# A convolution-attention block with a mixture of experts: bias rows in two fp32r parts, summed weight halves, padded expert rows, new orders

## The chip, the cores and the metric

The kernel runs on all 8 cores of one Trainium2 chip, each with one image of the batch of eight. The metric is the device time of one execution in microseconds, that of the slowest core. Before the change it was 95.85 us, the median of 3 runs (95.45 to 96.18).

## What is computed

Each image `x` has 256 channels and 1024 positions ("tokens"). First comes a linear attention with 8 heads of 32 channels on the channel-normalised image, with a residual; then a layer norm over each token's channels and a gated mixture of 8 experts, again with a residual.

```python
n = ln_c(x)                                # mean and variance over the 256 channels
Q, K = elu(wq n + bq) + 1, elu(wk n + bk) + 1
V = (wv n + bv) / L
KV = einsum('bhld,bhlv->bhdv', K, V)
Z = 1 / (einsum('bhld,bhd->bhl', Q, K.sum(-2)) + 1e-6)
x = x + wo (einsum(Q, KV, Z) * L) + bo
t = ln_t(tokens(x))
g = softmax(t @ W_gate + b_gate) - 0.25 * sigmoid(t @ W_thr + b_thr)
w = where(g >= 0, g, 0); w = w / w.sum(-1)
x = x + sum_e w[e] * (t @ W_exp[e] + b_exp[e])
```

## The kernel before

The 1024 tokens are 8 tiles of 128; two tiles are a pair, and the loads of the image (`x_in`, channels on partitions), of the tokens (`x_tok`, tokens on partitions) and the key and query stages go by pairs. The program is written by hand in Bass: each engine has its own list of calls at the end of its block, and that list is its order; engines wait for each other by semaphores alone. SyncE's queue issues the loads in the order of its list.

**Head.** TensorE (PE) begins with `warm_up`, 4 fp32 products whose result nothing reads. `spread_biases` copies a bias row to 128 partitions: `b_pad` is a tile of 97 partitions, zero but for the last, which the ScalarE queue loads from `b_rows`; a product with a tile of ones puts the sum over partitions, that row, into every partition of PSUM. Once for the 512 columns of the key and query biases, once for the 265 of the output bias, gate and threshold. `weight_means(n)` multiplies both halves (`k` = 0 and 1, 128 channels each) of the key weights (n = 0) or the query weights (n = 1) by a matrix of -1/256, to subtract the mean over channels; VectorE's `weights_in(n)` adds that to the weights. Then `project_keys(p)`, 4 products of 256 columns for each pair.

**Middle.** VectorE (DVE) takes token statistics (`input_stats(p)`), POOL turns them into scale and shift (`scale_input`), VectorE applies scale and bias to the projections in PSUM (`keys_out`, `queries_in`), ScalarE (ACT) takes the exponential, VectorE the map to `elu + 1` (`keys_map`, `queries_map`). `add_keys(p)` on TensorE multiplies keys with normalised tokens. ScalarE's `products_out` copies the result (`xk`) out of PSUM; `sum_keys` writes to the same bank and so waits for that copy. `form_kv`, `value_bias`, `form_mix` and `turn_queries` finish the attention's matrices.

**Experts.** All expert weights stand in one tile of three kinds, `we_raw` (as loaded), `we_hi` (its fp32r part, by ScalarE) and `we_lo` (the rest, by VectorE and POOL). A row has 10 columns of gate, threshold and one zero, then 8 times 256 columns. A product of tokens with weights is three fp32r products (high by high, high by low, low by high) for each of the two halves: `weight_columns`. `gate(t)` takes the first 266 columns (gate and expert 0), `experts(t, n)` the next 512 each, and 256 for the last. `step(s)` on each engine is the body for one tile. An fp32 product appears as two records for each instruction in the trace, an fp32r product as one.

Of the kernel before, what the change touches and what calls it, by code (L numbers as in the profile page):

```python
# [12 lines left out]
P = 128  # L13
# [6 lines left out]
E = 8  # L20
# [6 lines left out]
WC = GC + E * C  # L27
# [5 lines left out]
WARM_UP = 4  # L33
B_COLS = 3 * C + E + 1
B_ROW = 96
# [3 lines left out]
GROUPS = [slice(0, GC + 2 * C)] + [slice(GC + 2 * g * C, GC + 2 * (g + 1) * C) for g in (1, 2, 3)]  # L39
# [21 lines left out]
def build(nc, x_cm, x_tm, wk, wq, wv, wo, b_rows, b_value, w_gated, b_exp, out):  # L61
    ctx = ExitStack()
    with ctx:
        def sb(name, shape, dt=F32):
            return ctx.enter_context(nc.sbuf_tensor(name, shape, dt))
# [4 lines left out]
        def sem(name):  # L70
            return ctx.enter_context(nc.semaphore(name))
# [12 lines left out]
        kq_w = [sb(n, [P, K2, C]) for n in ("k_w", "q_w")]  # L84
        wv_t = sb("wv_t", [P, K2, C])
# [3 lines left out]
        b_pad = sb("b_pad", [B_ROW + 1, B_COLS])  # L89
        b_kq1 = sb("b_kq1", [P, 2 * C])  # L90
        b_og = sb("b_og", [P, C + E + 1])
# [97 lines left out]
        w_mean_done, w_set_in = sem("w_mean_done"), sem("w_set_in")  # L189
# [35 lines left out]
        @block.sync  # L225
        def _(sp):
            def load_image(p):
                sp.dma_start(x_in[:, p].rearrange("p k l -> p (k l)"), x_cm[p]).then_inc(cm_loaded[p], 16)

            def load_tokens(p):  # L230
                sp.dma_start(x_tok[:, pair(p)].rearrange("p t c -> p (t c)"), x_tm[p]).then_inc(tm_loaded[p], 16)

            def load_experts(g):
                at = GROUPS[g]
                width = at.stop - at.start
                sp.dma_start(we_raw[:, :, at], w_gated[:, 2 * at.start:2 * at.stop].rearrange("p (k c) -> p k c", c=width)
                             ).then_inc(ld_e[g], 16)

            def load_projection(n, m):
                sp.dma_start(wkq_t[:, n], m).then_inc(ld_w[n], 16)  # L240

            load_projection(0, wk)
            load_image(0)
            load_tokens(0)
            load_image(1)
            load_tokens(1)
            load_image(2)
            load_tokens(2)
            load_image(3)
            load_projection(1, wq)  # L250
            load_tokens(3)
            load_experts(0)
            sp.dma_start(wo_raw[:, :, :], wo).then_inc(ld_wo, 16)
            load_experts(1)
            sp.dma_start(wv_t[:, :, :], wv).then_inc(ld_wv, 16)
            sp.dma_start(be_raw[:, :], b_exp).then_inc(ld_be, 16)
            load_experts(2)
            load_experts(3)
            for t in range(TILES - 1):
                sp.wait_ge(y_set, t + 1)  # L260
                sp.dma_start(out[t], y[:, t]).then_inc(y_stored, 16)
            sp.wait_ge(last_step, len(LAST))
            sp.dma_start(out[TILES - 1], y[:, TILES - 1]).then_inc(y_stored, 16)
            sp.wait_ge(y_stored, 16 * TILES)

        @block.gpsimd
        def _(gp):
            gp.memset(b_pad[0:B_ROW, :], 0.0).then_inc(pad_set, 1)
# [44 lines left out]
            def experts_low(n):  # L313
                k, cols = PIECES[n][0], GROUPS[PIECES[n][1]]
                gp.wait_ge(we_hi_set, n + 1)
                gp.tensor_tensor(we_lo[:, k, cols], we_raw[:, k, cols], f32(we_hi[:, k, cols]),  # L316
                                 ALU.subtract).then_inc(we_lo_gp, 1)
# [77 lines left out]
            scale_input(0)  # L395
            scale_input(1)
            scale_input(2)
            add_bias(0)
# [5 lines left out]
            gp.wait_ge(qz_dve, 1)  # L404
            experts_low(6)
            dot_queries(1)
            experts_low(7)
            scale_tokens(0)
            scale_queries(1)
            scale_tokens(1)  # L410
            add_bias(1)
            dot_queries(2)
            for s in range(TILES):
                step(s)

        @block.scalar
        def _(act):
            act.dma_start(b_pad[B_ROW:B_ROW + 1, :], b_rows).then_inc(ld_b, 16)
            act.dma_start(b_v[:, :], b_value).then_inc(ld_bv, 16)

# [4 lines left out]
            def other_biases():  # L425
                act.wait_ge(bias_spread, 2)
                act.activation(b_og[:, :], p_bog[:, 0:C + E + 1], ACT.Copy).then_inc(bias_set, 1)
# [124 lines left out]

            projection_biases()
# [7 lines left out]
            experts_high(0)  # L561
            normalise(3)
            keys_exp(3)
            experts_high(1)
            experts_high(2)
            output_bias()
# [4 lines left out]
            key_sums_out()  # L571
            experts_high(4)
            experts_high(5)
            experts_high(6)
            queries_exp(1)
            queries_out(0)
            mix_out()
            experts_high(7)
            queries_exp(2)
            biases_high()  # L580
            token_power(0)
            tokens_high(0)
            token_power(1)
            gate_exp(0)
            queries_exp(3)
# [4 lines left out]
        def _(dve):  # L590
            def weights_in(n):
                dve.wait_ge(w_mean_done, n + 1)
                for k in range(K2):
                    dve.tensor_tensor(kq_w[n][:, k], turn_banks[n][:, 0:C], wkq_t[:, n, k], ALU.add).then_inc(w_set_in, 1)
# [20 lines left out]
            def input_means():  # L615
                dve.wait_ge(bo_mean_set, 1)
                dve.wait_ge(stats1_set, TILES)
                dve.tensor_scalar(mean1[:, :], stats1[:, :, 0], bo_mean[:, :], None, ALU.add).then_inc(mean1_set, 1)

# [187 lines left out]
            dve.memset(ones[:, :], 1.0).then_inc(ones_set, 1)  # L807
            weights_in(0)
# [4 lines left out]
            input_stats(2)  # L813
            keys_out(1)
            keys_out(2)
            input_stats(3)
            keys_map(1)
            weights_in(1)
            keys_map(2)
            keys_out(3)  # L820
            keys_map(3)
            queries_in(0)
            experts_low(0)
            queries_map(0)
            experts_low(1)
            experts_low(2)
            experts_low(3)
            input_means()
            dot_queries(0)
            denominator_sums(0)  # L830
            invert_denominators(0)
            scale_queries(0)
            mask_kv()
            queries_in(1)
            queries_map(1)
            queries_in(2)
            residual(0)
            queries_map(2)
            experts_low(4)
            tokens_low(0)  # L840
            denominator_sums(1)
            invert_denominators(1)
            experts_low(5)
            queries_in(3)
            residual(1)
            gate_logits(0)
            for s in range(TILES - 2):
                step(s)
# [4 lines left out]
        def _(pe):  # L853
# [15 lines left out]
            def spread_biases(to, at):  # L869
                pe.wait_ge(ones_set, 2)  # L870
                pe.wait_ge(pad_set, 1)
                pe.wait_ge(ld_b, 16)
                pe.matmul(to[:, 0:at.stop - at.start], ones[0:B_ROW + 1, :], b_pad[:, at], start=True, stop=True).then_inc(bias_spread, 1)  # L873

            def weight_means(n):
                pe.wait_ge(ld_w[n], 16)
                product(turn_banks[n][:, 0:C], [(cen_n[:, :], wkq_t[:, n, k]) for k in range(K2)]).then_inc(w_mean_done, 1)
# [104 lines left out]
            def gate(t):  # L982
                if t == 0:
                    split_ready(0)
                    pe.wait_ge(mix_set, K2)
                pe.wait_ge(n2_hi_set, t + 1)
                need(pe, acc_step, ACCS * (t - 1) + 1)
                need(pe, w_set, t)
                weight_columns(t, p_g[:, 0:GC + C], 0, GC + C).then_inc(gated, 1)
# [16 lines left out]
            def experts(t, n):  # L1006
                if t == 0:
                    split_ready(min(n + 1, 3))
                bank_free(t, n)
                width = 2 * C if n < 3 else C  # L1010
                weight_columns(t, expert_bank(t, n)[:, 0:width], GC + (2 * n + 1) * C, width).then_inc(experts_done, 1)
# [49 lines left out]
            def last_step_of_all():  # L1061
                s = TILES - 1
                experts(s, 0)
                turn_weights_out(s)
                expert_biases(s - 1)
                bank_free(s, 1)
                weight_columns(s, expert_bank(s, 1)[:, :], GC + 3 * C, 2 * C, expert_biases).then_inc(experts_done, 1)
                bank_free(s, 2)
                weight_columns(s, expert_columns(s, 5), GC + 5 * C, C).then_inc(experts_done, 1)
                weight_columns(s, p_sixth, GC + 6 * C, C).then_inc(experts_done, 1)  # L1070
                experts(s, 3)

            pe.wait_ge(ones_set, 1)
            warm_up(WARM_UP)
            spread_biases(p_bkq, slice(0, 2 * C))
            weight_means(0)
# [3 lines left out]
            project_keys(2)  # L1080
            project_keys(3)
            weight_means(1)
            add_keys(0)
# [4 lines left out]
            project_queries(1, 1)  # L1088
            sum_keys()
            project_queries(1, 1, 1)  # L1090
            form_kv()
            value_bias()
            project_queries(2)
            turn_queries(0)
            form_mix()
# [63 lines left out]
```

## Time and profile before

| | |
|---|---|
| median of 3 runs | 95.85 us |
| the profiled execution | 95.75 us |
| its span on the slowest core (core 3) | 93.6 us |
| spans of the 8 cores | 92.5 to 93.6 us |
| TensorE (PE) busy | 89.6 us, 96% |
| VectorE (DVE) busy | 67.6 us, 72% |
| POOL busy | 57.8 us, 62% |
| ScalarE (ACT) busy | 43.5 us, 47% |
| bytes moved | 6.49 MB |

The page and the views are of the slowest core unless another is named. "PEld" is TensorE's loading of weights, which overlaps its products. A busy time is the sum of durations, which overlap on a pipelined engine; where one operation follows another without a wait, the difference of their starts is what it costs.

### The profile page before, as it was taken

The page shows a single profiled execution, that of the slowest core. Times are in us where ns is not written, and L with a number is a line of the kernel's source. Part 1 is how long each engine was busy: PE and PEld are TensorE (multiplying, and loading weights), DVE is VectorE, ACT ScalarE, POOL GpSimd, SP SyncE. Part 2 cuts the span into 40 slices and gives each one's busy share as a digit, 9 for nine tenths or more (in the row PEclk, how much of TensorE's full clock was granted, in tenths as well). Part 3 has the DMA queues.
Part 4 walks back from the last instruction along what each step waited for, and adds up shares of the span by engine and source line. Part 5 has one row for each costly group of instructions (what it writes and reads, how often), then busy time and mean ns, then how long its engine had stood idle before and what let it go on. Part 6 is the DMA issues. An engine that isn't in the chain of part 4 may idle for free.

```text
span 93.6 us, 1665 instructions; the slowest of 8 cores (92.5 to 93.6 us)
## 1 busy us (share of the span) xinstructions
PE 89.6 (96%) x460; PEld 75.9 (81%) x460; DVE 67.6 (72%) x225; ACT 43.5 (47%) x129; POOL 57.8 (62%) x117
## 2 busy tenths in 40 slices
PE   5999999999999999999999999999999999999980
PEld 5567888888788888888878889789789889888870
DVE  1006797949778689899798869785767677699790
ACT  3121269699581970750744173254282352572200
POOL 6401479889005496594479999789919638549610
PEclk9999999999999999999999999999999999999998
DMA  0979999992000000000000100101000100101011
GB/s 1 347 136 273 309 251 255 317 323 78 0 7 4 0 0 0 0 7 0 0 7 0 56 0 0 56 4 56 7 0 0 56 0 16 40 0 54 2 56 56
DMA packets 4091, 6.49 MB, mean 69 GB/s; under 512 B 402, under 2 KB 1523, under 8 KB 4084
## 3 DMA queue, kind: packets, MB, share of 16 engines
q1 hardware_dynamic: 4080, 6.40, 22.9%
q8 instruction: 3, 0.05, 0.2%
q14 instruction: 4, 0.03, 0.1%
q10 hardware_dynamic: 4, 0.00, 0.1%
HBM read 5.36 MB, written 1.05 MB: 68 GB/s over the span
## 4 chain that ended last, share of the span: by engine, by line
PE 94%; DMA 3%; DVE 1%; issue 0%; DVEq 0%
PE bank L856 73%; PE bank L905 7%; PE bank L873 3%; DMA b_pad<-in_b_rows 3%; PE bank L947 2%; PE bank L964 2%; PE bank L1031 1%; PE bank L888 1%; PE bank L920 1%; PE bank L935 1%; PE bank L1019 1%; PE bank L927 1%; PE bank L913 1%; DVE y L790 1%; PE bank L1022 0%
## 5 line engine op out<-in xcount | busy, mean ns | idle before, releaser
L856 PE MATMUL bank<-we_hi,n_hi 128*128 128x512 f32 (+2 forms) x82 | 24.0, 374 | 0.0
L856 PE MATMUL bank<-we_hi,n_lo 128*128 128x512 f32 (+2 forms) x82 | 21.9, 348 | 0.0
L856 PE MATMUL bank<-we_lo,n_hi 128*128 128x512 f32 (+2 forms) x82 | 21.7, 345 | 0.0
L856 PEld LDWEIGHTS bank<-we_lo,n_hi 128*128 128x128 f32 x82 | 14.3, 189 | 2.0
L856 PEld LDWEIGHTS bank<-we_hi,n_lo 128*128 128x128 f32 x82 | 14.2, 189 | 2.0 <-DVE n_lo L693 0.2
L740 DVE SCALAR_TENSOR_TENSOR acc<-bank,w_scale,acc 128x256 f32<-128x256 f32 x28 | 13.5, 482 | 2.6 <-PE bank L856 2.3
L856 PEld LDWEIGHTS bank<-we_hi,n_hi 128*128 128x128 f32 x82 | 13.5, 189 | 1.6 <-DVE we_lo L604 0.2
L492 ACT ACTIVATE square<-x 128x256 f32<-128x256 f32 x8 | 3.3, 418 | 14.9 <-DVE x L687 14.8
L366 POOL TENSOR_TENSOR triple<-bias_sum,b_term 128x256 f32<-128x256 f32 x7 | 5.1, 732 | 5.8 <-ACT b_term L530 5.8
L856 PE MATMUL bank<-mix,q_turn 128*128 128x258 f32 x32 | 8.3, 380 | 0.0
L856 PE MATMUL bank<-q_w,x_in 128*128 128x256 f32 x32 | 8.0, 382 | 0.0
L905 PE MATMUL bank<-k_o,n 128*128 128x256 f32 x32 | 7.2, 379 | 0.0
L497 ACT ACTIVATE n_hi<-bank 128x256 fp32r<-128x256 f32 x8 | 3.1, 384 | 8.8 <-PE bank L964 8.7
L856 PEld LDWEIGHTS bank<-mix,q_turn 128*128 128x128 f32 x32 | 5.9, 189 | 1.1
L905 PEld LDWEIGHTS bank<-k_o,n 128*128 128x128 f32 x32 | 6.1, 190 | 0.8
L856 PEld LDWEIGHTS bank<-q_w,x_in 128*128 128x128 f32 x32 | 6.0, 190 | 0.9
L856 PE MATMUL bank<-k_w,x_in 128*128 128x256 f32 x28 | 6.2, 379 | 0.0
L316 POOL TENSOR_TENSOR we_lo<-we_raw,we_hi 128x512 fp32r<-128x512 f32 x2 | 2.6, 1290 | 5.8 <-DVE qz L670 5.8
L856 PEld LDWEIGHTS bank<-k_w,x_in 128*128 128x128 f32 x28 | 5.3, 190 | 0.7
L371 POOL TENSOR_TENSOR y<-acc,triple 128x256 f32<-128x256 f32 x7 | 5.2, 739 | 1.0
L310 POOL TENSOR_TENSOR x_res<-x_tok,b_og 128x512 f32<-128x512 f32 x4 | 5.1, 1286 | 0.0
L360 POOL TENSOR_TENSOR bias_sum<-pair_sum,scaled 128x256 f32<-128x256 f32 x7 | 5.1, 735 | 0.0
(119 smaller groups left out, 181.9 us busy)
## 6 DMA issues: line engine op xcount, KB each, us to landing
we_raw<-in_w_gated SPq DMA_DIRECT2D x3, 512.0 KB, 12.1
x_in<-in_x_cm SPq DMA_DIRECT2D x4, 256.0 KB, 7.0
x_tok<-in_x_tm SPq DMA_DIRECT2D x4, 256.0 KB, 7.2
out_x<-y SPq DMA_DIRECT2D x8, 128.0 KB, 1.7
we_raw<-in_w_gated SPq DMA_DIRECT2D x1, 522.0 KB, 10.6
wkq_t<-in_wk SPq DMA_DIRECT2D x1, 256.0 KB, 3.3
wkq_t<-in_wq SPq DMA_DIRECT2D x1, 256.0 KB, 8.1
wo_raw<-in_wo SPq DMA_DIRECT2D x1, 256.0 KB, 10.5
```

The source lines that it names most:

```text
L310: gp.tensor_tensor(x_res[:, pair(p)], x_tok[:, pair(p)], b_o.unsqueeze(1).to_broadcast([P, 2, C]), ALU.add).then_inc(x_res_set, 1)
L316: gp.tensor_tensor(we_lo[:, k, cols], we_raw[:, k, cols], f32(we_hi[:, k, cols]), ALU.subtract).then_inc(we_lo_gp, 1)
L360: gp.tensor_tensor(bias_sum[:, :], pair_sum[:, :], scaled7[:, t % 2], ALU.add).then_inc(bias_sum_set, 1)
L366: gp.tensor_tensor(triple[:, :], bias_sum[:, :], b_term[:, t % 2], ALU.add).then_inc(triple_set, 1)
L371: gp.tensor_tensor(y[:, t], acc[:, t % 2], triple[:, :], ALU.add).then_inc(y_set, 1)
L492: act.activation(square[:, :], x2[:, i], ACT.Square, accum_out=power[:, i:i + 1]).then_inc(power_set, 1)
L497: act.activation(flat(n2_hi[:, t % 2]), p_tn[:, 0:C], ACT.Copy).then_inc(n2_hi_set, 1)
L740: dve.scalar_tensor_tensor(acc[:, i], psum, w_scale[:, i, e:e + 1], acc[:, i] if base is None else base, ALU.mult, ALU.add).then_inc(acc_s ...
L856: m = pe.matmul(to, a, b, start=first and n == 0, stop=last and n == len(terms) - 1)
L873: pe.matmul(to[:, 0:at.stop - at.start], ones[0:B_ROW + 1, :], b_pad[:, at], start=True, stop=True).then_inc(bias_spread, 1)
L905: last = pe.matmul(p_xk[:, c * C:(c + 1) * C], n1[:, t, half(c)], k_o[:, t], start=t == 0 and c == 0, stop=t == TILES - 1, skip_group_chec ...
L947: last = pe.transpose(p_tq[:, (i * K2 + k) * P:(i * K2 + k + 1) * P], qz[:, p % 2, i, half(k)], ident[:, :])
```

## The change

The bias row is now loaded twice, to partition 32 and to partition 0 of a tile of 33 partitions; ScalarE rounds the whole tile to fp32r (`biases_split`), and VectorE writes into partition 32 what that rounding left (`row_biases_low`). One fp32r product with ones then adds the two parts. The second copy waits for the zeroing of the tile. VectorE adds the two halves of the key and query weights (`weight_pairs`), and `weight_means` is one product. Each expert row has 6 zero columns ahead, so that the gate begins at column 6 and expert 0 at column 16; a row has 2064 columns, where it had 2058. The warm-up has 7 products. The lists of all engines and of the loads are new.

```diff
-B_COLS = 3 * C + E + 1
-B_ROW = 96
+PAD = 6
+EC = PAD + GC
+WC = EC + E * C
-WARM_UP = 4
+WARM_UP = 7
+B_COLS = 3 * C + E + 2
+B_LOW = 32
+B_ROWS = B_LOW + 1
...
-            act.dma_start(b_pad[B_ROW:B_ROW + 1, :], b_rows).then_inc(ld_b, 16)
+            act.dma_start(b_pad[B_LOW:B_ROWS, :], b_rows).then_inc(ld_b, 16)
+            act.wait_ge(pad_set, 1)
+            act.dma_start(b_pad[0:1, :], b_rows).then_inc(ld_b, 16)
...
+            def biases_split():
+                act.wait_ge(ld_b, 32)
+                act.activation(b_parts[:, :], b_pad[:, :], ACT.Copy).then_inc(b_high_set, 1)
...
+            def weight_pairs(n):
+                dve.wait_ge(ld_w[n], 16)
+                dve.tensor_tensor(w_pair[:, n], wkq_t[:, n, 0], wkq_t[:, n, 1], ALU.add).then_inc(w_pair_set, 1)
...
+            def row_biases_low():
+                dve.wait_ge(b_high_set, 1)
+                dve.tensor_tensor(b_parts[B_LOW:B_ROWS, :], b_pad[B_LOW:B_ROWS, :], f32(b_parts[B_LOW:B_ROWS, :]),
+                                  ALU.subtract).then_inc(b_low_set, 1)
...
-                pe.matmul(to[:, 0:at.stop - at.start], ones[0:B_ROW + 1, :], b_pad[:, at], start=True, stop=True).then_inc(bias_spread, 1)
+                pe.wait_ge(ones_r_set, 1)
+                pe.wait_ge(b_low_set, 1)
+                pe.matmul(to[:, 0:at.stop - at.start], ones_r[:, :], b_parts[:, at], start=True, stop=True).then_inc(bias_spread, 1)
...
-                product(turn_banks[n][:, 0:C], [(cen_n[:, :], wkq_t[:, n, k]) for k in range(K2)]).then_inc(w_mean_done, 1)
+                pe.wait_ge(w_pair_set, n + 1)
+                pe.matmul(turn_banks[n][:, 0:C], cen_n[:, :], w_pair[:, n], start=True, stop=True).then_inc(w_mean_done, 1)
...
-                weight_columns(t, p_g[:, 0:GC + C], 0, GC + C).then_inc(gated, 1)
+                weight_columns(t, p_g[:, 0:GC + C], PAD, GC + C).then_inc(gated, 1)
...
-                weight_columns(t, expert_bank(t, n)[:, 0:width], GC + (2 * n + 1) * C, width).then_inc(experts_done, 1)
+                weight_columns(t, expert_bank(t, n)[:, 0:width], EC + (2 * n + 1) * C, width).then_inc(experts_done, 1)
...
             load_image(1)
+            load_image(2)
             load_tokens(1)
-            load_image(2)
             load_tokens(2)
+            load_projection(1, wq)
             load_image(3)
-            load_projection(1, wq)
...
-            sp.dma_start(wv_t[:, :, :], wv).then_inc(ld_wv, 16)
...
             load_experts(3)
+            sp.dma_start(wv_t[:, :, :], wv).then_inc(ld_wv, 16)
...
             scale_input(0)
+            add_bias(0)
             scale_input(1)
             scale_input(2)
-            add_bias(0)
```

The lists of TensorE, VectorE and ScalarE, where they differ most. TensorE before, from the warm-up to the key sum (`cen_n` is the matrix of -1/256, `wkq_t` the raw weights, `k_o` the keys, `k_fold` their sum):

```order
L867 MATMUL bank<-cen_n 128x128 x4
L873 MATMUL bank<-b_pad,ones 128x512
L856 MATMUL bank<-wkq_t,cen_n 128x256 x2
L873 MATMUL bank<-b_pad,ones 128x265
L888 MATMUL bank<-k_w,x_in 128x256 x2
L856 MATMUL bank<-k_w,x_in 128x256 x14
L856 MATMUL bank<-wkq_t,cen_n 128x256 x2
L905 MATMUL bank<-k_o,n 128x256 x8
L856 MATMUL bank<-q_w,x_in 128x256 x4
L905 MATMUL bank<-k_o,n 128x256 x8
L856 MATMUL bank<-q_w,x_in 128x256 x2
L913 MATMUL bank<-k_fold,ones 128x256
```

TensorE of the change over the same stretch, behind its seven warm-up products:

```order
L904 MATMUL bank<-w_pair,cen_n 128x256
L900 MATMUL bank<-b_parts,ones_r 128x512
L900 MATMUL bank<-b_parts,ones_r 128x266
L915 MATMUL bank<-k_w,x_in 128x256 x2
L884 MATMUL bank<-k_w,x_in 128x256 x10
L932 MATMUL bank<-k_o,n 128x256 x4
L904 MATMUL bank<-w_pair,cen_n 128x256
L884 MATMUL bank<-k_w,x_in 128x256 x4
L932 MATMUL bank<-k_o,n 128x256 x4
L884 MATMUL bank<-q_w,x_in 128x256 x4
L932 MATMUL bank<-k_o,n 128x256 x8
L884 MATMUL bank<-q_w,x_in 128x256 x4
```

The mean product stands ahead of both spreads, one instruction where there were two; the first `add_keys` and the query mean stand ahead of the last pair of keys; all of the second pair's queries stand ahead of the key sum.

VectorE before, from the key weights to the query weights (`sums` and `stats` are the token statistics, the `bank<-bank,rstd,b_kq` row is `keys_out`, two instructions for each pair):

```order
L594 TENSOR_TENSOR k_w<-bank,wkq_t 128x256 x2
L610 BN_STATS sums<-x_tok 128x6 x2
L613 BN_AGGR stats<-sums 128x2 x2
L627 SCALAR_TENSOR_TENSOR bank<-bank,rstd,b_kq 128x256 x2
L610 BN_STATS sums<-x_tok 128x6 x2
L613 BN_AGGR stats<-sums 128x2 x2
L632 SCALAR_TENSOR_TENSOR k_o<-k_e,bank 128x512
L610 BN_STATS sums<-x_tok 128x6 x2
L613 BN_AGGR stats<-sums 128x2 x2
L627 SCALAR_TENSOR_TENSOR bank<-bank,rstd,b_kq 128x256 x4
```

VectorE of the change, from its first addition to the second `keys_out`:

```order
L609 TENSOR_TENSOR w_pair<-wkq_t 128x256
L642 TENSOR_TENSOR b_parts<-b_pad,b_parts 1x778
L614 TENSOR_TENSOR k_w<-bank,wkq_t 128x256 x2
L630 BN_STATS sums<-x_tok 128x6 x2
L633 BN_AGGR stats<-sums 128x2 x2
L652 SCALAR_TENSOR_TENSOR bank<-bank,rstd,b_kq 128x256 x2
L630 BN_STATS sums<-x_tok 128x6 x2
L633 BN_AGGR stats<-sums 128x2 x2
L657 SCALAR_TENSOR_TENSOR k_o<-k_e,bank 128x512
L630 BN_STATS sums<-x_tok 128x6 x2
L633 BN_AGGR stats<-sums 128x2 x2
L609 TENSOR_TENSOR w_pair<-wkq_t 128x256
```

Two instructions are new ahead of the key weights, and one behind the third statistics.

ScalarE of the change, from the third keys' exponential (`k_e`) to the copy of the products (`xk`); before, the statement `output_bias` (`bo_copy`) stood behind two more expert pieces (`we_hi`), and the last two normalised tiles (`n`) ahead of the last keys' exponential:

```order
L478 ACTIVATE k_e<-bank,neg_one 128x512
L466 ACTIVATE we_hi<-we_raw 128x528
L456 ACTIVATE bo_copy,bo_mean<-b_og 128x256
L478 ACTIVATE k_e<-bank,neg_one 128x512
L471 ACTIVATE n<-x_tok,shift,rstd 128x256 x2
L466 ACTIVATE we_hi<-we_raw 128x528
L466 ACTIVATE we_hi<-we_raw 128x512 x2
L482 ACTIVATE q_e<-bank,neg_one 128x512
L448 ACTIVATE wo_c<-wo_raw 128x256 x2
L452 ACTIVATE wo_c<-wo_raw,wo_c 128x256 x2
L491 ACTIVATE xk<-bank 128x512
```

The operations are the same; the output bias has moved ahead of the last keys' exponential, which has changed places with the last two normalised tiles.

## Rows read from the trace of the kernel before

**Rows 1.** The page: GB/s in 40 slices of 2.34 us, and the chain's engines

```profile
GB/s 1 347 136 273 309 251 255 317 323 78 0 7 4 0 0 0 0 7 0 0 7 0 56 0 0 56 4 56 7 0 0 56 0 16 40 0 54 2 56 56
...
PE 94%; DMA 3%; DVE 1%; issue 0%; DVEq 0%
```

**Rows 2.** The chain in order of time, core 3: start us, us, what

```profile
0.73 2.43 DMA b_pad<-in_b_rows
...
3.29 2.04 PE bank L873 x2
5.33 1.71 PE bank L856 x4
7.04 0.86 PE bank L873 x2
7.90 0.90 PE bank L888 x4
8.80 6.91 PE bank L856 x32
...
25.20 0.59 PE bank L913 x2
```

**Rows 3.** Spans and granted clocks of the cores

```profile
core 3: 93.6 us, clock 0.997
...
core 5: 93.3 us, clock 0.998
```

**Rows 4.** Timeline of core 5, TensorE: start us, us, engine, line, operation, [idle before <-releaser]

```profile
9.09 5.45 PE L856 MATMUL bank<-k_w,x_in 128*128 128x256 f32 x24 [1.09 <-DMA x_in<-in_x_cm]
```

**Rows 5.** Timeline of core 1, TensorE

```profile
10.16 3.72 PE L856 MATMUL bank<-k_w,x_in 128*128 128x256 f32 x16 [0.17 <-DMA x_in<-in_x_cm]
```

**Rows 6.** Timeline of core 3, the head

```profile
0.73 0.74 POOL L268 MEMSET b_pad<- 96x777 f32 x1 [0.29 <-POOLq L1120]
...
4.28 0.33 PEld L856 LDWEIGHTS bank<-wkq_t,cen_n 128*128 128x128 f32 x1 [0.52 <-DMA wkq_t<-in_wk]
...
7.08 0.76 DVE L594 TENSOR_TENSOR k_w<-bank,wkq_t 128x256 f32<-128x256 f32 x2 [5.95 <-PE bank L856]
```

**Rows 7.** Timeline of core 3, VectorE, first keys and second statistics

```profile
10.03 0.88 DVE L627 SCALAR_TENSOR_TENSOR bank<-bank,rstd,b_kq 128x256 f32<-128x256 f32 x2 [1.32 <-POOL rstd L289]
10.82 0.74 DVE L610 BATCH_NORM_STATS2 sums<-x_tok 128x6 f32<-128x256 f32 x2
...
11.73 0.69 DVE L632 SCALAR_TENSOR_TENSOR k_o<-k_e,bank 128x512 f32<-128x512 f32 x1
...
12.34 0.75 DVE L610 BATCH_NORM_STATS2 sums<-x_tok 128x6 f32<-128x256 f32 x2
```

**Rows 8.** Timeline of core 3, ScalarE, to the copy of the products

```profile
18.07 1.09 ACT L456 ACTIVATE n<-x_tok,shift,rstd 128x256 f32<-128x256 f32 x2 [0.73 <-POOL shift L292]
19.07 0.67 ACT L463 ACTIVATE k_e<-bank,neg_one 128x512 f32<-128x512 f32 x1
19.64 1.15 ACT L451 ACTIVATE we_hi<-we_raw 128x522 fp32r<-128x522 f32 x2
20.68 0.40 ACT L441 ACTIVATE bo_copy<-b_og 128x256 f32<-128x256 f32 x1
...
21.08 0.62 ACT L451 ACTIVATE we_hi<-we_raw 128x512 fp32r<-128x512 f32 x1
...
22.43 0.41 ACT L433 ACTIVATE wo_c<-wo_raw 128x256 f32<-128x256 f32 x1
...
24.38 0.60 ACT L476 ACTIVATE xk<-bank 128x512 f32<-128x512 f32 x1 [0.25 <-PE bank L905]
```

**Rows 9.** Timeline of core 3, TensorE, the first tile's gate and experts

```profile
35.44 0.41 PE L856 MATMUL bank<-we_hi,n_lo 128*128 128x266 f32 x2
35.69 0.62 PE L856 MATMUL bank<-we_hi,n_hi 128*128 128x512 f32 x2
36.14 0.62 PE L856 MATMUL bank<-we_lo,n_hi 128*128 128x512 f32 x2
```

## What I predict, and why

> **What bounds the kernel now.** I read the chain that ended last first: TensorE holds 94% of it [rows 1]. Its list in order of time shows no wait of TensorE from 3.29 us to the end [rows 2], so only work taken from TensorE, or an earlier start of its stream, can shorten the kernel. Then the head. On core 3, the slowest, TensorE waits for the bias row (issued at 0.73, 2.43 us), then spends 2.04 us on the first spread, 1.71 on the weight means, 0.86 on the second spread, and the key projections begin at 7.90 [rows 2]. The four 128x256 records of the means take 0.428 us each, the 32 from 8.80 on take 6.91, 0.216 each [rows 2]: the same form at half and at full speed, 1.2 and then 2.4 GHz. (The granted clock of the whole span is 0.997 [rows 3], so that figure doesn't tell of it.) TensorE had worked without a break since 3.29 when its rate doubled.
>
> Then the other cores, since the slowest sets the time. Core 5 ends after 93.3 us, 0.3 behind core 3 [rows 3], for another reason: its TensorE waited 1.09 us for the second image block, until 9.09 [rows 4]. Core 1 waited for the third block, the sixth load of the queue, until 10.16 [rows 5]. So the head has a second floor beneath the bias chain: the arrival of the image blocks.
>
> **The sum, against the profiled execution's 95.75 us** (span 93.6 and 2.15 around it; the runs' median is 95.85, so I take off the difference alone).
>
> *Start of the keys.* New order: warm-up of seven, one mean product, two fp32r spreads, keys. The key weights arrive by 4.28 [rows 6]. The added pair sum costs half of the 0.76 that two such additions take [rows 6], 0.38: about 4.7. The one mean product (two records of 0.428 at half speed [rows 2]) ends at 5.5. Beside it runs the bias chain: the zeroing (0.74 from 0.73 [rows 6]) lets the second copy of the row go at 1.5; with the first copy's 2.43 us it lands at 4.0. The ScalarE split has 778 columns; no such row exists, and by 0.52 for 522 (two pieces in 1.04 [rows 8]) I take 0.8: 4.8. The VectorE subtraction of one partition of 778 columns, by 0.38 for 256, is at most 1.15; I take 1.0: 5.9 with the hand-overs. `weights_in(0)` stands behind it on VectorE, and its first half (0.38) frees the keys at about 6.4 to 6.6. The spreads meanwhile: two 512-column fp32r products take 0.45 [rows 9], so one is 0.23, or 0.46 at half speed, and the second half of that; before, they took 2.04 and 0.86. All of this is hidden: core 3 may start keys 1.3 us earlier, core 5 about as before.
>
> But the first two tiles of keys take 1.73 (eight records of 0.216), so TensorE is at the second image block at 8.3, and that block, fourth in the queue before and after, comes at about 9.1. Core 3 began it at 7.90 + 0.90 + 0.86 = 9.66 [rows 2]. It gains **0.6**, core 5 **nothing**.
>
> *The query means.* Half of the second mean, two of four records at 0.216: **0.43** on every core, on the path.
>
> *The padding.* An expert product now begins 16 columns into its row, not 266 or more with a shift of 10; the gate's begins 6 in. What a 512-column product loses against full streaming: 0.2275 each against 0.216 for a record of the same 512 cycles. The gate's products began at the tile's first column and take 0.25 for two of 266 [rows 9], 0.47 ns a column; the experts', off it, 0.44. No gain shows from a start at the row's beginning, so I take **0**; the other end is the whole loss (rival below), and nothing excludes a small loss, for which I allow 0.2.
>
> *The orders.* They cost TensorE only where another engine is late, so I lay the new lists out from the second image block at 9.09. TensorE: keys 1 and 2, `add_keys(0)` at 12.55, the mean at 14.28, keys 3 to 16.44, `add_keys(1)`, first queries at 18.16, `add_keys(2)` at 19.89, `add_keys(3)` 21.62 to 23.35, queries 1 to 25.08, key sum. VectorE waits for the second token block, now sixth in the queue, hence 10.2 [rows 5]; by start-to-start times a statistics block is 0.91, a bias-and-scale pair 0.79, a map 0.61 [rows 7]. Statistics 1, map 0 (11.7; needed 12.55), statistics 2, the pair sum 0.38 (13.0; needed 14.28), keys_out 1, statistics 3, map 1 (15.3; needed 16.44), keys_out 2, query weights 0.76 (16.9; needed 18.16). Each is ready 0.8 us or more ahead. The keys' scale comes 1.32 after the statistics [rows 7]; POOL now does `add_bias(0)` between, but about 12.3 is still ahead of VectorE at 13.0. ScalarE, by start-to-start times, from the third exponential at 16.1: 0.57, piece 0.52, bias 0.40, exponential 0.57, two normalised tiles 1.00, three pieces 1.56 [rows 8]: 20.7; the query exponential, 0.57: 21.4; output weights, 22.43 to 24.13 before, 1.70 [rows 8]: 23.1. The copy of the products starts when `add_keys(3)` ends, 23.4, and takes 0.60: 24.0, 1.1 before the key sum at 25.08, where before it ended 0.2 before (24.98 against 25.20 [rows 2, 8]). Behind the key sum VectorE takes `queries_in(1)` (0.79 by the same form) and the mask ahead of the first scaled queries, and TensorE puts `form_mix` (four records, 0.87) ahead of `turn_queries`, which about cancels. So the orders cost **0**, by these margins; with no cover each late microsecond would cost one. The value weights move to the queue's end, but loads stop by the tenth slice, 23.4 us [rows 1], and they are needed at 25.7. The six columns more on the first expert pieces, and POOL's extra memset, lie in idle time of those engines.
>
> Core 5: 93.3 - 0.43 = 92.9. Core 3: 93.6 - 0.6 - 0.43 = 92.6. The slowest is now 92.9, 0.7 less than 93.6: **95.1 us**, 0.7% below the median. That is within what a measurement of this kernel can tell from no change, about 1% (0.96 us).
>
> **Rivals.** *The padding pays.* If the whole loss is a matter of where a row begins, 138 products of 512 columns (18 in each of seven tiles, 12 in the last) give back 0.0145 us or so each, 2.0, and the shorter ones perhaps 0.5: 92.6 us. For it: the loss is there in every pair, and has no wait beside it. Against: the gate's rows. The Trainium skill, "SBUF — State Buffer", Specifications (TRN2), says that SBUF is read in lines of 16 bytes and that each crossing into a new line costs: an expert row that began 8 bytes past such a line touched 129 lines for 128, by which an estimate of the gain is under 0.3 us and the result 94.8, inside the forecast's own spread. The gate's rows do not show that price.
>
> *New waits in the middle.* If VectorE or ScalarE slips past its margins, the copy of the products is the tightest place: 1.9 us late there is 0.8 on the path: 95.9.
>
> *The clock rises late.* TensorE now idles for about 0.5 us before the mean product and again before the spreads, and the slow stretch is half as full as core 3's was. If the keys of the first two blocks begin at half speed, each pair takes 3.46, not 1.73. At half speed until 10.0 it costs 0.9 (96.0), until 12 about 1.9 (97.0). It decides for slower from about 11.5 us. For it: core 3 needed unbroken work from 3.29 on. Against: the warm-up is nearly twice as long, and core 5 with its 1.09 us wait stayed fast. The Trainium skill, "TensorE: Matmul & The Clock Gate", Part 1, says that the throttled state is the default and that activity releases it, so fewer and shorter products speak against this change; core 3's doubling after steady work agrees with that rule.
>
> *The second bias row is late* (the other sign, one mechanism). `weights_in(0)`, and so all keys, now stands on VectorE behind the subtraction, that behind the split, that behind both copies. If the row lands at L, keys start at L + 2.5; they have 0.8 to spare before the second image block, so each microsecond past 4.8 costs one, and slower by over 1% begins at 6.5. An image block took 7.0 from issue (2.10 to 9.09), which is the far bound: L = 8.5, 98.8 us. The near bound is the first copy's 2.43, the only row of this form, and I take that; a landing at 6.7 gives 97.0.
>
> **How the numbers follow.** No waits, padding worth nothing: 0.46, at 95.1, its own spread 94.5 to 95.7, of which 0.10 lies more than 1% below. Padding pays: 0.18, 92.6. New waits: 0.12, 95.9. Late clock: 0.12, 96.0 to 97.3, of which 0.08 is over 1%. Late bias row: 0.12, 97.0. Faster by over 1%: 0.18 + 0.10 = 0.28; slower: 0.12 + 0.08 = 0.20; within 1%: 0.52. The range leaves out the padding's case and the far end of the last, 0.20 in all: 94.4 to 97.3.
>
> **What would show it.** Right: first keys at 6.4 to 6.8 on every core; the slow cores then waiting for an image block at about 9; the query mean as two records; pairs of 512-column products still 0.45 to 0.46 apart; no wait of TensorE between 10 and 34 us. Wrong: pairs at 0.43 (padding pays); key records of 0.43 us (clock); VectorE waiting for ScalarE's split past 6 us (bias row); TensorE waiting at the key sum for the copy (new waits). A second image block that lands at 8, not 9, would let the whole 1.0 of core 3 through, and my floor would be the wrong step.

## The result: slower, because TensorE reached its full rate late

The changed kernel takes 97.77 us (median of 4 runs, 96.72 to 106.27) against 95.89 for the kernel before beside it (95.45 to 96.18): ratio 1.0149, 95% interval 1.0092 to 1.0206. I had forecast 95.1 us (94.4 to 97.3) and given "slower" 0.20. In some runs two or more cores stand near a granted clock of 0.83 throughout and take some 10 us longer; ratios leave these runs out, for a kernel with hardly any others (e1_fill3, e5_bias_alone) I read its cores at 1.0 instead, and for the last four kernels below nearly every core of every run, of the kernel before too, was near 0.83, so that like is compared with like.

The profiled execution took 97.64 us: a span of 94.9 and 2.74 around it (before 93.6 and 2.15). So 1.3 of the 1.9 us between the two lie in the span, which the following explains; why 0.6 more lies around it, no run shows. Spans of the changed kernel's cores, to be read beside [rows 3]:

```profile
core 0: 91.6 us, clock 1.000
...
core 2: 92.3 us, clock 1.000
...
core 5: 94.9 us, clock 0.999
...
core 7: 92.0 us, clock 1.000
```

Cores 0, 2 and 7 end 1.3 us or more ahead of the slowest of before; the other five take 93.3 to 94.9. Cores that run one program on the same sizes now lie 3.3 us apart, and the granted clock doesn't tell them apart. The chain of the slowest, core 5, in order of time (start us, us, what), answers to [rows 2]:

```profile
1.50 3.22 DMA b_pad<-in_b_rows
...
4.74 0.86 ACT b_parts L434
...
5.63 0.97 DVE b_parts L642
...
6.73 0.98 PE bank L900 x2
7.72 2.00 PE bank L915 x4
9.72 5.88 PE bank L884 x20
```

The new bias chain, which begins behind the zeroing of `b_pad`, ends the first wait. Then the keys: four records in 2.00 and twenty in 5.88, where the 32 of [rows 2] took 0.216 each, so 24 would take 5.2. One by one in the trace, they start 0.43 us apart, behind the first, until 12.5 us and 0.216 apart from 12.8 on: half rate (1.2 GHz), then full rate (2.4). TensorE's rows of five cores (start us, us, engine, line, operation, idle before and its releaser) show what differs:

```profile
5.24 0.70 PE L904 MATMUL bank<-w_pair,cen_n 128*128 128x256 f32 x2 [0.83 <-DVE w_pair L609]
6.32 0.59 PE L900 MATMUL bank<-b_parts,ones_r 33*128 33x512 f32 x2 [0.38 <-DVE b_parts L642]
6.84 1.13 PE L915 MATMUL bank<-k_w,x_in 128*128 128x256 f32 x4
7.81 4.48 PE L884 MATMUL bank<-k_w,x_in 128*128 128x256 f32 x20
12.19 1.97 PE L932 MATMUL bank<-k_o,n 128*128 128x256 f32 x8
...
6.61 0.98 PE L900 MATMUL bank<-b_parts,ones_r 33*128 33x512 f32 x2 [1.16 <-DVE b_parts L642]
7.52 2.07 PE L915 MATMUL bank<-k_w,x_in 128*128 128x256 f32 x4
...
5.00 1.22 PE L904 MATMUL bank<-w_pair,cen_n 128*128 128x256 f32 x2 [0.59 <-DVE w_pair L609]
6.73 0.98 PE L900 MATMUL bank<-b_parts,ones_r 33*128 33x512 f32 x2 [0.52 <-DVE b_parts L642]
7.65 2.07 PE L915 MATMUL bank<-k_w,x_in 128*128 128x256 f32 x4
9.51 6.08 PE L884 MATMUL bank<-k_w,x_in 128*128 128x256 f32 x20
15.43 0.81 PE L932 MATMUL bank<-k_o,n 128*128 128x256 f32 x3
...
5.24 1.22 PE L904 MATMUL bank<-w_pair,cen_n 128*128 128x256 f32 x2 [0.83 <-DVE w_pair L609]
...
4.20 0.82 PE L904 MATMUL bank<-w_pair,cen_n 128*128 128x256 f32 x2
6.24 0.59 PE L900 MATMUL bank<-b_parts,ones_r 33*128 33x512 f32 x2 [1.23 <-DVE b_parts L642]
6.76 1.13 PE L915 MATMUL bank<-k_w,x_in 128*128 128x256 f32 x4
```

The first five rows are core 0's; the next two are core 3's, the next five core 5's, then one of core 6, and the last three are core 7's. From its spreads to the first `add_keys` core 0 needs 5.87 us, core 5 8.70: 2.83 longer for the same products, and with its start 0.41 later that is nearly all of the 3.3 between their spans. Cores 0, 2 and 7 run the first keys tile in 1.13 us, the five others in 2.07, the levels 2.4 and 1.2 GHz; the five come to full rate at 10.3 to 12.8 us. On every core TensorE is idle ahead of the mean, of the spreads or of both, 0.93 to 1.23 us in sum; core 3 of before was idle there for 0.17.

### The profile page after: what moved, and what is told of

It reads as the page before. It is cut to its first block, busy times and chain, and to the rows that moved or that the text cites. A ratio compares the mean times of both kernels' runs of the same rounds, so it can differ in the third digit from the quotient of the medians.

```text
span 94.9 us, 1671 instructions; the slowest of 8 cores (91.6 to 94.9 us)
## 1 busy us (share of the span) xinstructions
PE 90.0 (95%) x460; PEld 76.9 (81%) x460; DVE 69.7 (73%) x228; ACT 44.9 (47%) x130; POOL 57.7 (61%) x118
## 4 chain that ended last, share of the span: by engine, by line
PE 87%; DVE 4%; DMA 3%; ACT 1%; POOL 1%; issue 1%; DVEq 0%; POOLq 0%
PE bank L884 68%; PE bank L932 7%; DMA b_pad<-in_b_rows 3%; PE bank L915 2%; DVE acc_last L815 2%; PE bank L991 2%; PE bank L974 2%; PE bank L900 1%; DVE b_parts L642 1%; PE bank L1058 1%; PE bank L947 1%; PE bank L962 1%; ACT b_parts L434 1%; PE bank L1046 1%; POOL b_pad L276 1%; PE bank L954 1%
## 5 line engine op out<-in xcount | busy, mean ns | idle before, releaser
L884 PE MATMUL bank<-k_w,x_in 128*128 128x256 f32 x28 | 8.0, 447 | 0.0
L884 PEld LDWEIGHTS bank<-k_w,x_in 128*128 128x128 f32 x28 | 6.6, 237 | 1.3
L652 DVE SCALAR_TENSOR_TENSOR bank<-bank,rstd,b_kq 128x256 f32<-128x256 f32 x8 | 3.5, 485 | 3.7 <-PE bank L884 3.7
L332 POOL TENSOR_TENSOR q_dot<-q_o,k_sum 128x512 f32<-128x512 f32 x3 | 4.2, 1388 | 2.4 <-DVE q_o L669 2.4
```

The lines of the kernel that those rows point to most:

```text
L332: gp.tensor_tensor(q_dot[:, p % 2], q_o[:, pair(p)], k_sum[:, :].unsqueeze(1).to_broadcast([P, 2, C]), ALU.mult).then_inc(q_dot_gp, 1)
L652: dve.scalar_tensor_tensor(k_banks[p][:, at], k_banks[p][:, at], rstd1[:, t:t + 1], b_kq1[:, 0:C], ALU.mult, ALU.add).then_inc(k_t_set, 1)
L884: m = pe.matmul(to, a, b, start=first and n == 0, stop=last and n == len(terms) - 1)
```

## The experiments

Theory A: idle TensorE ahead of the keys delays its full rate. Rivals: B, the late bias row and key weights themselves hold the keys; C, the padding; D, the new orders. "Late" below is a core that runs the first keys tile in 1.9 us or more in the profile, which is one execution of each kernel.

**e4_old_spread** (the bias part undone):

```
-WARM_UP = 7
+WARM_UP = 4
-            weight_means(0)
             spread_biases(p_bkq, slice(0, 2 * C))
+            weight_means(0)
...
-                pe.matmul(to[:, 0:at.stop - at.start], ones_r[:, :], b_parts[:, at], start=True, stop=True).then_inc(bias_spread, 1)
+                pe.matmul(to[:, 0:at.stop - at.start], ones[0:B_ROW + 1, :], b_pad[:, at], start=True, stop=True).then_inc(bias_spread, 1)
```

> The changed kernel with its bias part undone: four warm-up products, one row of b_pad on partition 96, spread in fp32 over 97 rows ahead of the mean; the weight halves added, the padding and the new orders stay. Theory A: the fp32 spreads keep TensorE at work ahead of the keys, the first keys tile takes about 1.1 us on all or nearly all cores and the kernel is at the time before less the 0.4 us of the query mean, ratio 0.99 to 1.00. Rival B also sees no loss here, 0.99 to 1.00, but through a spread that waits for one early DMA alone. Rivals C and D: the loss stays, 1.01 to 1.02.

Measured: 0.9939 (0.9892 to 0.9985), spans 91.0 to 92.6. One core is late (5, with 1.92); it is at full rate from 8.7 us and ends at 92.3. The loss is gone, so padding and orders (C, D) don't make it. Core 0:

```profile
2.92 1.92 PE L884 MATMUL bank<-b_pad,ones 97*128 97x512 f32 x2
4.63 0.89 PE L888 MATMUL bank<-w_pair,cen_n 128*128 128x256 f32 x2
5.35 0.61 PE L884 MATMUL bank<-b_pad,ones 97*128 97x266 f32 x2
6.12 1.10 PE L899 MATMUL bank<-k_w,x_in 128*128 128x256 f32 x4 [0.16 <-DVE k_w L603]
```

Up to the keys TensorE is idle only for 0.16 us just ahead of them, and they run at the full rate from 6.12.

**e3_no_pad** (the changed kernel with this edit) and **e8_orders** (the kernel before with the lists of calls of the change, and nothing else of it):

```
-PAD = 6
+PAD = 0
```

> The changed kernel without its padding (0 columns in place of 6). Theory A, and rivals B and D: no difference to the changed kernel, 1.01 to 1.02 of the kernel before, 512-column pieces of fp32r at 0.232 us from start to start as in both kernels. Rival C (the shifted columns cost time in the tiles): ratio 1.00.

> The kernel before with the new orders alone: old bias row in fp32 over 97 rows, means of two products, no padding, four warm-up products. The prediction's step (the orders cost nothing) gives 0.995 to 1.005, and the run with the old spread but summed weight halves lies 0.4 us below this one. The rival that the orders cost or save something themselves: outside 0.99 to 1.01.

Without padding: 1.0227 (1.0142 to 1.0312), not told apart from the changed kernel. C falls. The orders alone: 0.9934 (0.9901 to 0.9966), a little under what was expected: 0.6 us won. None of its eight cores waits more than 0.2 us for an image block, where core 5 waited 1.09 in [rows 4]; whether that is all of it stays open. e4_old_spread, which has the summed halves besides, is not 0.4 us below it: its slowest span is (92.2 against 92.7 on the mean of the runs), but 2.8 us lie around that span and 2.1 around the other's. Why, no run shows.

**e1_fill3** and **e2_no_gaps** (work in the idle pieces; e1 is this diff with `WARM_UP` left at 7):

```
-WARM_UP = 7
+WARM_UP = 10
+FILL = 3
...
             weight_means(0)
+            warm_up(FILL)
             spread_biases(p_bkq, slice(0, 2 * C))
```

> The changed kernel with three more warm-up products (0.48 us each at half rate) between the mean of the key weights and the first bias spread, where TensorE stood idle for 0.4 to 1.2 us. Theory A (TensorE's idle pieces ahead of the keys delay its full rate: in the changed kernel five of eight cores still ran the first keys tile in 2.07 us instead of 1.13): some of the late cores come to 1.1 us for that tile, but not all, since the idle piece between warm-up and mean (0.6 to 1.1 us) stays; ratio to the kernel before 1.00 to 1.01. Rival B (the late bias row or the late key weights hold the keys, and the rate is only a by-product): the same five or so cores stay at 2.07, the spreads start up to 0.5 us later, ratio 1.015 to 1.02. Rivals C (padding) and D (new orders): 1.015, as the changed kernel.

> As the run above, with ten warm-up products ahead of the mean instead of seven, so that TensorE has work from 1 us to the spreads on every core. Theory A: all eight cores run the first keys tile in about 1.1 us and the other keys in about 4.5, the spans come to those of the three early cores of the changed kernel plus up to 0.5 us for the later mean, 92 to 93 us, ratio 0.985 to 0.995. Rival B: the keys start up to 1 us later and nothing is won, 1.015 to 1.025. Rivals C and D: 1.015.

e1: no ratio; seven of eight cores run the first keys tile in 1.13, more than A had expected, and the five of them that stood at 1.0 have spans of 91.4 to 92.1. The eighth still waited 0.60 for the sum of the weight halves, took 2.07 and ended at 95.2. e2: **0.9891** (0.9853 to 0.9929), no late core, spans 91.6 to 93.1. Core 3 of e2, the last but one to begin its keys:

```profile
1.05 4.64 PE L896 MATMUL bank<-cen_n 128*128 128x128 f32 x20 [1.05 <-DVE cen_n L832]
5.48 1.06 PE L905 MATMUL bank<-w_pair,cen_n 128*128 128x256 f32 x2
6.33 1.11 PE L896 MATMUL bank<-cen_n 128*128 128x128 f32 x6
7.37 0.62 PE L901 MATMUL bank<-b_parts,ones_r 33*128 33x512 f32 x2
7.92 1.13 PE L916 MATMUL bank<-k_w,x_in 128*128 128x256 f32 x4
8.89 4.48 PE L885 MATMUL bank<-k_w,x_in 128*128 128x256 f32 x20
```

Its keys begin 0.27 later than core 5's in the changed kernel, and it ends at 92.5, 2.4 earlier. On four other cores of e2 TensorE still idles 0.32 to 1.32 us ahead of the spreads; there the mean had already run at the full rate (0.60 us), and none is late. Products whose result nobody reads win 2.5% over the changed kernel: B falls, A stands.

**e6_warm4** (more idle time; in the changed kernel):

```
-WARM_UP = 7
+WARM_UP = 4
```

> The changed kernel with four warm-up products, as the kernel before has, in place of seven: the warm-up ends at about 3 us instead of 4.2, so that TensorE is idle 1.2 to 2.5 us ahead of the mean on every core. Theory A: six to eight cores run the first keys tile at half rate, most of them as late as the latest of the changed kernel, ratio 1.02 to 1.03. If the rate were only a by-product of the late bias row: 1.015, as the changed kernel, with as many late cores as there.

Measured: 1.0200 (1.0153 to 1.0248); all eight cores late, spans 93.5 to 95.2. Core 1:

```profile
1.05 2.07 PE L895 MATMUL bank<-cen_n 128*128 128x128 f32 x8 [1.05 <-DVE cen_n L831]
4.18 1.22 PE L904 MATMUL bank<-w_pair,cen_n 128*128 128x256 f32 x2 [1.06 <-DVE w_pair L609]
6.78 0.98 PE L900 MATMUL bank<-b_parts,ones_r 33*128 33x512 f32 x2 [1.38 <-DVE b_parts L642]
7.70 2.07 PE L915 MATMUL bank<-k_w,x_in 128*128 128x256 f32 x4
```

As A has it. The time alone would not tell: its interval overlaps the changed kernel's. The count of late cores does, eight against five.

**e5_bias_alone** (the kernel before with the bias part only):

```
-WARM_UP = 4
+WARM_UP = 7
...
+            weight_means(0)
             spread_biases(p_bkq, slice(0, 2 * C))
-            weight_means(0)
...
-                pe.matmul(to[:, 0:at.stop - at.start], ones[0:B_ROW + 1, :], b_pad[:, at], start=True, stop=True).then_inc(bias_spread, 1)
+                pe.matmul(to[:, 0:at.stop - at.start], ones_r[:, :], b_parts[:, at], start=True, stop=True).then_inc(bias_spread, 1)
```

> The kernel before with the bias part of the change alone (row split in two, 33-row fp32r spreads behind the mean, seven warm-up products); means of two products over each half, no padding, old orders. Theory A (idle TensorE ahead of the keys): the mean, four fp32 records in place of two, starts as soon as the weights are there and takes 1.7 us at half rate instead of 1.2 behind a wait for the sum of the halves, so that idle time ahead of the spreads shrinks to 0.2 to 0.8 us; at most three cores run the first keys tile at half rate, ratio 1.000 to 1.012. A rival E (it is the smaller work of the fp32r spread that keeps the rate down, wherever the idle time lies): as many late cores as in the changed kernel, five or more, ratio 1.015 to 1.025.

Inconclusive. One late core in the profile, as A expected, but the only run with no core near 0.83 took 97.31 us, near the rival's figure, and over six runs 12 of the 36 cores at 0.98 to 1.0 ended after 93.7 us.

**e7_one_row** (made to beat both: one row, two products in place of two rows and one):

```
-WARM_UP = 7
+WARM_UP = 8
...
+        b_row = sb("b_row", [1, B_COLS])
+        b_high = sb("b_high", [1, B_COLS], F32R)
+        b_low = sb("b_low", [1, B_COLS], F32R)
+        ones_r = sb("ones_r", [1, P], F32R)
...
+                product(to[:, 0:at.stop - at.start], [(ones_r[:, :], b_high[:, at]), (ones_r[:, :], b_low[:, at])]).then_inc(bias_spread, 1)
...
+            spread_biases(p_bkq, slice(0, 2 * C))
             weight_means(0)
-            spread_biases(p_bkq, slice(0, 2 * C))
```

> A version of the changed kernel made for both points: the bias row and its low part stay on partition 0 as two one-row tiles (one DMA, no zeroed rows, no second copy), spread by two accumulating one-row fp32r products ahead of the mean, with eight warm-up products. Theory A: the low part is there at about 4.8 us instead of 6.1 to 6.7, TensorE has work from 1 us to the keys, the keys start at 6.7 to 7.0 at the full rate on at least six cores, ratio 0.982 to 0.992. If the one-row products count less than the others for the rate, or cost more than 0.5 us each, it stays at 1.00 or above.

A plain miss: 1.0186 (1.0147 to 1.0225), five late cores. Core 0:

```profile
1.05 3.79 PE L890 MATMUL bank<-cen_n 128*128 128x128 f32 x16 [1.05 <-DVE cen_n L826]
4.79 0.76 PE L879 MATMUL bank<-b_high,ones_r 1*128 1x512 f32 x1
5.36 0.62 PE L879 MATMUL bank<-b_low,ones_r 1*128 1x512 f32 x1
5.91 1.22 PE L899 MATMUL bank<-w_pair,cen_n 128*128 128x256 f32 x2
...
7.80 2.07 PE L910 MATMUL bank<-k_w,x_in 128*128 128x256 f32 x4
```

No idle piece, and still half rate. Idle time alone was not the whole story. Theory F: it counts with how many rows TensorE works. Two runs test it from both sides, with the same products in the same places of the list.

**e9_full_rows**, against e7 (the other rows are zeroed by GpSimd):

```
-        b_high = sb("b_high", [1, B_COLS], F32R)
-        b_low = sb("b_low", [1, B_COLS], F32R)
-        ones_r = sb("ones_r", [1, P], F32R)
+        b_high = sb("b_high", [P, B_COLS], F32R)
+        b_low = sb("b_low", [P, B_COLS], F32R)
+        ones_r = sb("ones_r", [P, P], F32R)
```

and **e10_before_one_row**, against the kernel before:

```
-        b_pad = sb("b_pad", [B_ROW + 1, B_COLS])
+        b_pad = sb("b_pad", [1, B_COLS])
...
-                pe.matmul(to[:, 0:at.stop - at.start], ones[0:B_ROW + 1, :], b_pad[:, at], start=True, stop=True).then_inc(bias_spread, 1)
+                pe.matmul(to[:, 0:at.stop - at.start], ones[0:1, :], b_pad[:, at], start=True, stop=True).then_inc(bias_spread, 1)
```

> The run with two one-row products per bias piece, with one difference: both parts lie on the first of 128 rows that are otherwise zero, so that the same products at the same places and of the same length use all 128 rows instead of one. Theory F (what counts for TensorE's rate is not only that it is at work but with how many rows: one-row products count nearly as idle time): all or nearly all cores run the first keys tile in 1.1 us, ratio 0.98 to 0.99. Theory A in its first form (idle time alone) has no account of the one-row run, in which TensorE had work throughout and five of eight cores were late; what it allows is that the fp32r type of these products or their place is the reason, and then this run stays at five late cores and 1.015 to 1.02.

> The kernel before with its bias row on partition 0, spread by fp32 products over one row in place of 97, of which 96 were zero; nothing else is changed, and each spread takes as long as before (1.9 us for 512 columns at half rate). Theory F: the spread no longer counts as work, and as in the changed kernel several of the eight cores run the first keys at half rate until 9 us or later; ratio 1.01 to 1.025. Theory A in its first form: TensorE has as much work as before, no difference, 0.995 to 1.005.

e9: 0.9876 (0.9833 to 0.9918), no late core. e10: **1.0275** (1.0232 to 1.0318), all eight late. Core 0 of e9, which began its spreads as e7's core 0 did:

```profile
4.86 0.76 PE L883 MATMUL bank<-b_high,ones_r 128*128 128x512 f32 x1
5.42 0.63 PE L883 MATMUL bank<-b_low,ones_r 128*128 128x512 f32 x1
5.85 0.90 PE L903 MATMUL bank<-w_pair,cen_n 128*128 128x256 f32 x2
...
7.36 1.31 PE L914 MATMUL bank<-k_w,x_in 128*128 128x256 f32 x4 [0.34 <-DVE k_w L613]
```

And core 3 of e10, against [rows 2]:

```profile
3.05 2.07 PE L870 MATMUL bank<-b_pad,ones 1*128 1x512 f32 x2
5.05 2.08 PE L854 MATMUL bank<-wkq_t,cen_n 128*128 128x256 f32 x4
7.06 1.25 PE L870 MATMUL bank<-b_pad,ones 1*128 1x265 f32 x2
8.23 2.07 PE L885 MATMUL bank<-k_w,x_in 128*128 128x256 f32 x4
10.10 6.08 PE L854 MATMUL bank<-k_w,x_in 128*128 128x256 f32 x20
```

Without the 96 zero rows of its spread the kernel before shows the changed kernel's fault, and worse. But the rows are not all that differs. Around one-row products the next start comes 0.13 to 0.17 us later than in an even run of 128-row ones: the four records of the mean and the step to the next product take 2.01 us in e10, 1.71 in [rows 2]. On core 0 of e7 and of e10 there are seven such pauses between the warm-up and the keys, about 1.0 us by the starts in the trace, as much as the idle time of the changed kernel; on core 0 of e9 it is about 0.4 up to its mean. So that one-row products do not bring the rate up is shown; whether the few rows or these pauses are the reason, no run tells.

**e11_97_rows** (in the changed kernel) and **e12_full_rows_again** (e9 once more):

```
-B_LOW = 32
+B_LOW = 96
```

> The changed kernel with the low row of the bias on partition 96 in place of 32, so that its two fp32r spreads use 97 rows in place of 33 for the same time (about 0.9 us together at half rate); the idle pieces of 0.3 to 1.2 us ahead of the mean and of the spreads stay. If the idle pieces are most of the changed kernel's loss (theory A, with the rows of theory F as a smaller part): no great change, three to six late cores, ratio 1.005 to 1.02. If the 33 rows are most of it: at most two late cores, ratio 0.985 to 1.00.

> The run with both bias parts on 128 rows once more, beside the run above. Theory F: the first keys tile in 1.1 us on seven or eight cores, spans of 91 to 93 us where the granted clock is 1.0, ratio 0.98 to 0.992; it would be the version that beats both kernels. If the earlier ratio, at a granted clock of 0.83, does not carry over: 0.995 or above.

e11: 1.0100 (1.0064 to 1.0135), five late cores. So idle time is enough for a loss with 97 rows too. What part of the loss the 33 rows have stays open, since the idle pieces ahead of the spreads grew as well, to 0.81 to 2.25 us. e12: no late core again, but 0.9943 (0.9907 to 0.9978), above what F gave: the gain is 0.6 to 1.2% by the two runs at a granted clock of 0.83, and at 1.0 it was not tried. At 1.0, e2_no_gaps has the lowest ratio; e4_old_spread and e8_orders are below 1 by their intervals too, and these overlap with e2's.

## Why the prediction was wrong, point by point

- **The cause was on the list, as the rival "the clock rises late", with 0.12; the step that failed is the reason against it**: "the warm-up is nearly twice as long, and core 5 with its 1.09 us wait stayed fast". In the sum it is the term "the first two tiles of keys take 1.73 (eight records of 0.216)", full rate from the first key on; on core 5 the first tile alone took 1.86 from start to start, and half rate lasted until 12.5. The idle time was forecast about right (0.5 us twice; 0.93 to 1.23 in sum), its effect was put at nothing. Core 5 of before waited after its rate had risen, which says nothing on a wait ahead of the rise: its mean, at 4.39, ran four records in 1.03 (line below). And a longer warm-up that ends at 4.2 leaves idle what follows: e6 (shorter) made all cores late, e1 (less idle) one, e2 (no idle time ahead of the rise) none. The Trainium skill, "TensorE: Matmul & The Clock Gate", Part 1, has the throttled state as the default that activity releases. I had cited it as speaking against this change and weighed it too low; e6 and e2 agree with it.

```profile
4.39 1.03 PE L856 MATMUL bank<-wkq_t,cen_n 128*128 128x256 f32 x4
```

- **The rival's price was too small.** I had half speed cost 0.9 until 10 us and 1.9 until 12, counted from the second image block, because the first tile seemed hidden. Core 5 lost 2.83: until 12.5 it would be 2.1 by that price, and the spreads and the rest of the first tile were not hidden.
- **The floor was wrong, in the direction that I had named.** On core 0 the keys start at 6.84 and no wait for an image block follows; it ends at 91.6, not at 92.6 or later. The floor is lower, not gone: core 0 of e2 waits 0.60 us for an image block, until 9.41, and is the slowest of that execution at 93.1. Had all cores risen early, the change would have won more than I gave it: e2 shows 92.8 for the slowest on the mean of its runs, against 93.6 for before.
- **The start of the keys**: 6.4 to 6.6 forecast, 7.5 to 7.7 on four cores. The second copy of the row took 3.22 us, not 2.43; the split 0.86 (0.8) and the subtraction 0.97 (1.0) were right; the spreads took 0.98 at half rate where I had 0.7. The copy is the chain's mis-sized term, and A's idle pieces come from it and from the key weights.
- **Query mean**: two records, 0.43 in the chain at 17.32, as forecast. **Padding, nothing**: right. The first pair of the changed kernel, core 5, is 0.46 from start to start, 0.45 in [rows 9]; over the whole trace such a product stands 0.232 us from the next in both kernels, where I had 0.2275:

```profile
37.67 0.62 PE L884 MATMUL bank<-we_hi,n_hi 128*128 128x512 f32 x2
38.13 0.63 PE L884 MATMUL bank<-we_lo,n_hi 128*128 128x512 f32 x2
```

- **Orders, nothing**: no cost, as forecast; the chain of core 5 has no wait of TensorE between 7.72 and the last tile; core 2 waits 0.56 for a normalised tile of ScalarE ahead of its first `add_keys`, at 12.79, and still ends at 92.3. That they win 0.6 us by themselves (e8) I had not seen.
- **The second bias row**: it landed at 4.7, in the range where I had it cost nothing by itself. That the same delay empties TensorE, I had put into another rival; the two are one mechanism.

## What to carry to other kernels

Ahead of the first long run of products, look at TensorE's idle pieces not as time that others cover but as what its rate then depends on; an edit that shortens warm-up work or inserts hand-overs there can cost more later than it saves. Products that nobody reads, put into these pieces, are cheap against that (those of e2 use all 128 rows; the one-row products of e7 did not do it). Read the rate from the duration of one record of a known form on every core, not on one core and not from the mean granted clock.

## What the runs showed of the hardware that I had not expected

- Products over one row did not bring the rate up as the same products over 128 or 97 rows did (e7 and e9: five and no late cores; e10 and before: eight and none). Few rows and pauses of 0.13 to 0.17 us around these products come together here; which of the two it is stays open.
- The granted clock hides the first half-rate stretch: core 5 of the changed kernel has 1.00 from 11 to 12 us, with three records in that microsecond (first line below). A fall after an early rise it does show. Core 2 of e3_no_pad idled 2.01 us ahead of its spreads, ran its first keys tile in 1.13, and then fell to 0.50, again with three records in a microsecond (the other two lines; window, its length, busy us and counts of PE, PEld, DVE, ACT, POOL, granted clock, DMA share, GB/s):

```profile
11.00:12.00 1.00, 1.00 (x3) 0.80 (x3) 0.47 (x2) 0.00 (x0) 0.26 (x1) 1.00 1.09 302
...
7.00:9.00 2.00, 1.44 (x6) 1.14 (x7) 1.97 (x7) 0.88 (x2) 0.00 (x0) 1.00 0.93 299
...
10.00:11.00 1.00, 1.00 (x3) 0.74 (x3) 0.10 (x1) 0.00 (x0) 0.90 (x4) 0.50 0.89 215
```

- Whether a core is late is not settled by the length of its idle piece: in the changed kernel core 3 idled 1.16 us ahead of its spreads and was late, core 7 idled 1.23 and was not. Their means tell part of it. Core 7's rate had risen in its mean (0.82 us, where core 3's took 1.22), and so ahead of that wait; core 0's by the start of its mean (0.70). Why it rose there and not on core 6, which waited the same 0.83 us and started its mean at the same 5.24, no run here shows. In the kernel before, too, the rise differs on equal work: the four records of the mean took 1.03 to 1.07 us on four cores, 1.67 on one and 1.91 on three.
